# Bidirectional state-space layers with attention and experts: POOL's C products at states 1 and 6, skip sum, softplus chain and normalisation re-timed

## The edit

The second product on POOL moves from state 11 to state 6, and both are issued behind the `dbx` of a later state (4 and 9). ACT scales `xc` in place by the skip weights, two blocks in the round before and two in state 3, in place of writing `tmp`; POOL adds the result behind the product of state 6, not of state 1. PE's low projection and ACT's copy of it stand a state earlier, the cast at the end of that state. `w`, `ln`, `v` and POOL's sums of the softplus stand a state later; casts, x copies, reciprocal root, affine and POOL's normalisation move as the tables say.

```diff
-PE_LOW = 2
+PE_LOW = 1
-ACT_LOW, ACT_CAST = 3, (11, 14)
+ACT_LOW, ACT_CAST = 2, (7, 15)
-ACT_U, ACT_W, ACT_LN, ACT_V = 6, 7, 8, 9
+ACT_U, ACT_W, ACT_LN, ACT_V = 6, 8, 9, 10
-ACT_SQUARE, ACT_RSTD, ACT_AFFINE = 8, 10, 13
-ACT_X_LATE = 3
-ACT_X = {ACT_X_LATE: (0,), 9: (1, 2), 10: (3,)}
+ACT_SQUARE, ACT_RSTD, ACT_AFFINE = 8, 10, 14
+ACT_X = {3: (0,), 9: (1, 2), 11: (3,)}
-ACT_SKIP = {14: (0, 1), 15: (2, 3)}
-POOL_C = (1, 11)
-POOL_SUB, POOL_T1 = (6, 14), (8, 10)
-POOL_DELTA, POOL_DU = 11, 12
-POOL_NORM, POOL_FINAL = 13, 15
+ACT_SKIP_AHEAD, ACT_SKIP = {15: (0, 1)}, {3: (2, 3)}
+POOL_C = (1, 6)
+POOL_SKIP = 6
+POOL_C_SLOT = {4: 1, 9: 6}
+POOL_SUB, POOL_T1 = (6, 14), (9, 11)
+POOL_DELTA, POOL_DU = 12, 12
+POOL_NORM, POOL_FINAL = 14, 15
...
             def add_skip(ch):
-                k = POOL_C[0]
+                k = POOL_SKIP
                 pool.wait_ge(skip_made.sem, skip_made.at(ch.g, MC))
-                pool.wait_ge(pool_cmul_done.sem, pool_cmul_done.at(ch.g, 1))
-                nc.gpsimd.tensor_tensor(hc[:, k % 2], hc[:, k % 2], tmp[:, :, :], ALU.add).then_inc(skip_added.sem, 1)
+                pool.wait_ge(pool_cmul_done.sem, pool_cmul_done.at(ch.g, pool_products(k + 1)))
+                nc.gpsimd.tensor_tensor(hc[:, k % 2], hc[:, k % 2], xc[:, ch.half], ALU.add).then_inc(skip_added.sem, 1)
...
-                    if s - 2 in POOL_C:
-                        times_c(cur, s - 2)
-                    if s - 2 == POOL_C[0]:
-                        add_skip(cur)
+                    if s in POOL_C_SLOT:
+                        times_c(cur, POOL_C_SLOT[s])
+                        if POOL_C_SLOT[s] == POOL_SKIP:
+                            add_skip(cur)
                     prepare(s, nxt)
...
             def add_state(ch, s):
-                if s == POOL_C[0]:
+                if s == POOL_SKIP:
                     pe.wait_ge(skip_added.sem, skip_added.at(ch.g, 1))
...
+                    if s == POOL_C[0] + 2:
+                        add_state(cur, s - 2)
                     if s in PE_C_FIRST:
                         widen_c(cur, s)
-                    if s in (POOL_C[0] + 1, POOL_C[0] + 2):
+                    if s == POOL_C[0] + 1:
                         add_state(cur, s - 2)
...
+            def skip_x(ch, blocks):
+                for m in blocks:
+                    act.wait_ge(weights_loaded.sem, weights_loaded.at(ch.stage, 16 * NW))
+                    act.wait_ge(low_made.sem, low_made.at(ch.g, 1))
+                    act.wait_ge(du_ready.sem, du_ready.at(ch.g, 1))
+                    nc.scalar.mul(xc[:, ch.half, m, :], xc[:, ch.half, m, :], skip[:, ch.back, m:m + 1]
+                                  ).then_inc(skip_made.sem, 1)
...
             def read_step(ch, m):
                 if m == 0:
-                    act.wait_ge(skip_added.sem, skip_added.at(g - 1, 1))
...
+            def cast_low(ch):
+                g, half = ch.g, ch.half
                 act.wait_ge(c_ready.sem, c_ready.at(g - 1, 0))
                 nc.scalar.copy(bc_parts[:, half, :], LOWB[0:NLOW]).then_inc(split_step.sem, 1)
...
-                            if s != ACT_X_LATE:
-                                take_x(s, nn)
+                            take_x(s, nn)
...
-                        if c == 3 and s == ACT_X_LATE:
-                            take_x(s, nn)
+                            skip_x(nxt, ACT_SKIP_AHEAD.get(s, ()))
+                            skip_x(cur, ACT_SKIP.get(s, ()))
+                        if c == 3 and s == ACT_LOW:
+                            cast_low(nxt)
```

More of the change, by code:

```diff
@@ L824, in take_x @@
                     if m == 0:
-                        act.wait_ge(skip_made.sem, skip_made.at(g - 2, MC))
+                        act.wait_ge(skip_added.sem, skip_added.at(g - 2, 1))
                     act.wait_ge(conv_made.sem, conv_made.at(g, m + 1))
@@ L836, in seed @@
                         if prv is not None and prv.back:
-                            act.wait_ge(rstd_ready.sem, rstd_ready.at(prv.dir, 1))
+                            act.wait_ge(close_free.sem, close_free.at(prv.g, VAR))
                     elif m == 1:
@@ L874, in prepare @@
                 g, half, back = ch.g, ch.half, ch.back
[L875 to L879, removed]
                 for m in ACT_STEP.get(s, ())[:1]:
@@ L895, in prepare_later @@
                 g, half, back = ch.g, ch.half, ch.back
+                for n in range(2):
+                    if s == ACT_CAST[n]:
+                        act.wait_ge(split_step.sem, split_step.at(g, (2, 4)[n]))
+                        rows = slice(PARTS[n + 1], rest.stop)
+                        nc.scalar.copy(bc_parts[rows, half, :], low[rows, :]).then_inc(split_step.sem, 1)
                 for m in ACT_STEP.get(s, ())[1:]:
@@ L901, in prepare_later @@
                                          ).then_inc(v_ready.sem, 1)
[L902 to L907, removed]
             def make_decay(ch):
@@ L935, in close @@
                     nc.scalar.copy(fo[:, k, :], OUT[k]).then_inc(close_free.sem, 1 if k < KC - 1 else 1 + CLOSE - KC)
+                if ch.back and s == ACT_AFFINE:
+                    act.wait_ge(norm_step.sem, norm_step.at(ch.dir, 1))
+                    for k in range(KC):
+                        nc.scalar.activation(fo[:, k, :], fo[:, k, :], ACT.Identity, bias=ln_b[:, k:k + 1],
+                                             scale=ln_w[:, k:k + 1]).then_inc(norm_step.sem, 1)
                 if ch.back and s == ACT_SQUARE:
@@ L945, in normalise @@
                     nc.scalar.activation(rstd, VARB, ACT.Ln, bias=eps5[:, 0:1]).then_inc(close_free.sem, 1)
+                if s == ACT_RSTD + 1:
                     act.wait_ge(close_free.sem, close_free.at(ch.g, VAR))
                     nc.scalar.activation(rstd, rstd, ACT.Exp, scale=-0.5).then_inc(rstd_ready.sem, 1)
[L948 to L952, removed]
             def start(c0, c1):
@@ L965, in start @@
                         keep_low(c0)
+                        cast_low(c0)
                     prepare(s, c0)
                     prepare_later(s, c0)
+                    skip_x(c0, ACT_SKIP_AHEAD.get(s, ()))
                     if s == DS - 1:
```

## The computation

```python
xz = x @ ip
xin, z = jnp.split(xz, 2, axis=-1)
xc = silu(conv4(xin) + cb)
dbl = xc @ xp
dt, Bm, Cm = dbl[..., :16], dbl[..., 16:32], dbl[..., 32:]
delta = softplus(dt @ dw + db)
A = -exp(alog)
# for each of 16 states s, over time:
#   h = exp(delta * A[:, s]) * h + delta * xc * Bm[:, s];  y += h * Cm[:, s]
y = y + xc * Dpar
out = (y * silu(z)) @ op
# forward + backward, layer norm with ln_w and ln_b, mean of two orders, residual
```

## Baseline

| | before |
|---|---|
| median of 3 runs | 12090.0 us (12086.88 to 12092.48) |
| profiled execution, its time / its span | 12090.3 us / 12088.5 us |
| PE busy | 10981.4 us, 91% |
| VectorE (DVE) busy | 10884.6 us, 90% |
| ACT busy | 8712.2 us, 72% |
| POOL busy | 8968.5 us, 74% |
| scans (L1097) | 6994.3 us busy, 301.6 us idle ahead |
| dbx on POOL (L599) | 5907.1 us busy, x2048 |
| granted PE clock | 0.976 |

### Profiler output for the unedited kernel

How to read it: one execution, slowest core, us unless ns; L and a number is a source line. 1 busy time by engine, 2 the same in 40 slices (tenths; PEclk the granted TensorE clock), 3 DMA queues, 4 the chain that set the end, 5 groups by cost and what they waited for, 6 DMA issues and landing times. The chain is left out here.

```text
span 12088.5 us, 144834 instructions
## 1 busy us (share of the span) xinstructions
PE 10981.4 (91%) x30070; PEld 5426.6 (45%) x30070; DVE 10884.6 (90%) x11428; ACT 8712.2 (72%) x16649; POOL 8968.5 (74%) x3404
## 2 busy tenths in 40 slices
PE   7999999999999999989999999999999999977899
PEld 3444444444444444444444444444444444434577
DVE  6999999999999999989999999999999999955333
ACT  6777777877777778777777778777777778731232
POOL 5888888888888888878888888888888888820000
PEclk9999999999999999999999999999999999987999
DMA  2111111111111211111111111121111211110000
GB/s 63 49 51 47 53 57 53 52 56 56 51 50 48 60 51 54 55 50 55 49 51 48 57 56 54 52 60 50 51 50 48 62 52 54 53 32 0 4 9 10
DMA packets 446019, 578.53 MB, mean 48 GB/s; under 512 B 89504, under 2 KB 426320, under 8 KB 445152
## 3 DMA queue, kind: packets, MB, share of 16 engines
q1 hardware_dynamic: 445152, 569.40, 16.4%
HBM read 518.84 MB, written 50.38 MB: 47 GB/s over the span
## 5 line engine op out<-in xcount | busy, mean ns | idle before, releaser
L1097 DVE TENSOR_TENSOR_SCAN hs<-a_bank,dbx 128x384 f32<-128x384 f32 (+1 forms) x7936 | 6994.3, 938 | 301.6 <-ACT a_bank L974 200.0
L599 POOL TENSOR_TENSOR dbx<-du,b_wide 128x1536 f32<-128x1536 f32 x2048 | 5907.1, 2901 | 65.1 <-DVE hs L1097 48.4
L974 ACT ACTIVATE a_bank<-delta,decay 128x384 f32<-128x384 f32 x7936 | 4593.0, 581 | 1744.3 <-DVE hs L1097 1694.0
L645 PE MATMUL y_bank<-hc,ident 128*128 128x512 f32 x12288 | 5760.7, 605 | 0.0
L645 PEld LDWEIGHTS y_bank<-hc,ident 128*128 128x128 f32 x12288 | 2318.3, 193 | 2538.2 <-issue 2316.1
L1043 DVE TENSOR_TENSOR hc<-hs,c_bank 128x1536 f32<-128x1536 f32 x1792 | 3099.9, 1730 | 2.9 <-PE c_bank L631 1.6
L653 PE MATMUL prep_bank<-X,w_in 128*128 128x384 f32 x4144 | 1498.2, 495 | 196.8 <-DVE hs L1097 176.3
L540 POOL TENSOR_TENSOR hc<-hs,c_wide 128x1536 f32<-128x1536 f32 x256 | 743.8, 2905 | 1203.2 <-DVE hs L1097 1203.0
L689 PE MATMUL prep_bank<-xin,tap_diag 128*128 128x384 f32 x3120 | 1116.0, 493 | 62.7 <-ACT prep_bank L842 62.7
L631 PE MATMUL c_bank<-bc_parts,pick 112*128 112x384 bf16 x1792 | 595.8, 332 | 608.3 <-DVE hc L1043 598.5
L653 PEld LDWEIGHTS prep_bank<-X,w_in 128*128 128x128 f32 x4144 | 756.1, 191 | 821.8 <-DVE hs L1097 258.1
(11 more groups left out here) (165 smaller groups left out, 9956.2 us busy)
## 6 DMA issues: line engine op xcount, KB each, us to landing
b_wide<-bc_scratch SPq DMA_DIRECT2D x2052, 192.0 KB, 3.0
c_wide<-bc_scratch SPq DMA_DIRECT2D x256, 192.0 KB, 4.0
fwd_scratch<-fo SPq DMA_DIRECT2D x64, 384.0 KB, 2.6
fwd_in<-fwd_scratch SPq DMA_DIRECT2D x64, 384.0 KB, 3.5
res_scratch<-fo SPq DMA_DIRECT2D x32, 384.0 KB, 3.1
fwd_in<-res_scratch SPq DMA_DIRECT2D x32, 384.0 KB, 3.6
w_in<-in_L_conv_in_proj SPq DMA_DIRECT2D x9, 1024.0 KB, 5.5
bc_scratch<-low SPq DMA_DIRECT2D x129, 48.0 KB, 2.6
```

Of the source, the lines that this page charges most:

```text
L599: nc.gpsimd.tensor_tensor(dbx_buffer(cur, s)[:, :, 1:], du[:, cur.half], wide(b_wide[:, s % SLOTS, :]), ALU.mult).then_inc(dbx_ready.sem, 1)
L645: last = nc.tensor.matmul(y_bank[:, c:c + 512], ident[:, :], flat[:, c:c + 512], start=(s == 0), stop=(s == DS - 1))
L974: return nc.scalar.activation(decay_bank(n)[:, 1:1 + HALF], delta[:, ch.half, c, :], ACT.Exp, scale=decay[:, ch.back, c, s:s + 1])
L1097: nc.vector.tensor_tensor_scan(hs[:, s % 2, c, first:], decay_bank(n)[:, first:1 + HALF], dbx_buffer(cur, s)[:, c, first:], 0.0, ALU.mult, ...
```

## On the chip

The edit hardly moved the run time (-0.18%).

The changed kernel takes 12067.96 us (median of 20 runs, 12063.98 to 12073.39), the kernel before in the same comparison 12092.43 us (median of 20 runs). The ratio is 0.9982, with a 95% interval of 0.9975 to 0.9989: faster by 24 us, 0.18%, so within the 0.2% that the prediction gave a chance of 0.17. The forecast was 12030 us, 60 us faster.

What follows compares the result with a forecast made beforehand. VectorE was taken as the bound in the scan stages; 1.1 us a round won less 0.2 and 0.3 lost gives 0.6 us x 128 = 75 us, cut to 60 us: 12030 us, range 11950 to 12120.

Steps and rivals of the forecast that it cites:

- VectorE is the bound and its work is unchanged, so only waits move: Scan stages: a state takes VectorE about 5.06 us; 14 of 16 C products stay on it, so only waits can change.
- 1.1 us a round goes at states 3 and 4: VectorE's waits there go: skip sum no longer ahead of dbx of state 4, low projection a state earlier; 1.1 us removed.
- About 0.3 us is lost at state 9, to Ln beside two x copies: At state 9 ACT gets Ln, about 1.47 us, beside two x copies ahead of its second decay factor; about 0.3 us lost.
- strongest way to slower: PE stands at state 6 until the skip sum, x and ACT late; 1.5 us a round lost, 12140 us; slower 0.17.
- About 0.2 us is lost at state 13, POOL running ten full operations without slack: State 6's last scan to dbx of state 13: POOL 28.7 us against VectorE's 28.7 us, some 0.2 us lost.
- The 165 us that the forecast took from the list of waits for all there is to win: VectorE's waits for decay factors and dbx in the scan stages, 1.3 us a round, about 165 us over 128 rounds.

## Review

### Why the prediction was partly right: the direction and the gain, not the price of state 9

**Main cause.** The change is faster by only 24 us because a new wait at state 9 takes back most of what it wins. With the skip sum behind the product of state 6, PE, which runs its program in order, stands at the sum of state 6 until POOL has done it; the x projection of block 2 behind that sum comes late, ACT waits for it ahead of Ln, and VectorE waits for ACT's next decay factor, in the mean 1.29 us in a forward and 1.08 us in a backward round. With only that x projection issued ahead of the sum of state 6, the kernel took 11938.7 us in place of 12068 us: this wait costs 129 us, net of what showed elsewhere when it went. With the skip sum left out (the output then lacks that term), the kernel took 11931.84 us, which shows the sum to be what held PE.

**VectorE is the bound and its work is unchanged, so only waits move: right.** Its products and scans have the same counts and durations (1730 ns a product, 938 and 939 ns a scan), and every kernel tried changed its time by waits.

**1.1 us a round goes at states 3 and 4: right in place, a little low in size.** These states lost 1.35 us (forward) and 1.25 us (backward) before and nothing after. Putting the low projection alone back a state later cost 70 us and brought back 0.50 and 0.68 us of it, most of it at state 3, ACT waiting 112.0 us for the projection again. The wait of VectorE for POOL's `dbx` at state 4, most of 66.0 us before, stayed away. The forecast put it down to the skip sum alone, but the product of state 1 left POOL's queue ahead of that `dbx` as well; the two were not tried apart. The forecast left out what went elsewhere in the round: 0.17 us (forward) and 0.90 us (backward) at states 12 and 13, and 0.19 us (backward) at state 0. Which of the moves freed it was not tried.

**About 0.3 us is lost at state 9, to Ln beside two x copies: the term that failed.** It measured 1.29 us (forward) and 1.08 us (backward), and it wasn't ACT's own load: with the x block there in time, the same copies and Ln left 0.03 us. The forecast counted only what ACT has to run, not when the second copy's input is ready. It did name the chain, as its strongest way to slower (PE stands at state 6, x late, ACT late, 1.5 us a round), but left it out of the sum. It could have been summed from the profile before: `y_bank` has 12288 matmul records over 128 rounds of 16 states, six a state, about 0.43 us apart, 2.57 us in all; a C row takes 0.17 us and the x projection 1.29 us. Together that is 4.0 us behind the end of the skip sum, itself two POOL operations, 6.0 us, behind the last scan of state 6: some 10.0 us. ACT then has a copy, Ln and the decay factor, some 2.3 us, which makes 12.3 us. In a forward round VectorE is at state 9 after 3.41 + 5.06 = 8.5 us and wants that factor behind one scan and one product more, at 11.0 us. By this estimate it waits 1.3 us.

Six records are three matmuls of 512 columns in f32, two records each. The Trainium skill, "FP8 and Floating Point Precision", section "TensorE Precision Notes", says that true FP32 takes four passes through the array. The trace agrees: two records, 0.86 us at the 2.4 GHz level (granted clock 0.98), are about 2060 clocks, four times 512 and a little.

**About 0.2 us is lost at state 13, POOL running ten full operations without slack: hidden by the wait at state 9.** In the changed kernel VectorE waited for `dbx` once in all (16.0 us). With the x projection issued ahead of the sum of state 6, so that state 9 no longer waits, forward rounds lost 0.25 us there, at the first scan of state 13, waiting for POOL's `dbx`: the forecast had this term right for a kernel without the longer wait ahead of it.

**Not in the forecast.** State 7 of forward rounds, which has no product on VectorE to hide anything, lost 0.70 us in the mean. In 38 of the 56 rounds it was 0.38 us, where a cast of 0.51 us and an output copy of 0.48 us stand together on ACT; in the other 18 it was 1.37 us, where ACT also waits for PE's output projection, up to 1.0 us. With the cast alone moved to state 11 the mean fell to 0.32 us, but the kernel took 12068.26 us, no change, since state 9 waits for the same x block anyway: states 7 and 9 together lost 1.99 us before that move and 1.97 us after it. In backward rounds state 10 loses 0.59 us, where ACT waits 0.53 us for PE's variance and then has the seed of the convolution and a 1.47 us pass of the softplus; it stayed in every kernel tried (0.59 to 0.74 us), the one with the x block early included, so it is not part of the chain from the skip sum, and its own cause was read from the timeline only.

**The sum.** Forecast: 1.1 won and 0.5 lost, 0.6 us a round. Measured: forward rounds 0.42 us longer, backward rounds 0.72 us shorter, 0.15 us a round won in the mean, some 19 us over 128 rounds, and a first scan 6.4 us earlier. States 3 and 4 less state 9 alone give nearly that, about 0.1 us won a round. What the forecast did not hold, state 7 against states 12 and 13 in forward rounds, state 10 against states 12, 13 and 0 in backward rounds, cancels in the mean, and that is luck. The measured time lies inside the stated range, though the gain is less than half of the forecast.

### What to carry to other kernels

When a step on a side engine is put between a product and its use, look at what stands behind that use in the consumer's in-order program: the wait delays all of it, and the engine at the far end need not be the one that waits. Count the work behind the wait with the records of the trace, and move independent work ahead of the wait, as one x projection issued a state earlier was worth 129 us here. A wait that is removed ahead of a later, fixed wait is worth nothing until that one is gone: 0.38 us a forward round won at state 7 came back as 0.36 us at state 9.

### What had not been expected

The idle time that the profile counts ahead of the scans rose by 15.5 us (301.6 to 317.1) while the kernel became 24 us faster, and the scans' busy time fell by 29.8 us (6994.3 to 6964.5) at the same mean of one. VectorE's records overlap (938 ns long, 855 ns apart), so that a start which is late by less than the overlap shows as busy time, not as a wait: lists of waits alone would have said that the change loses. The lengths of rounds, from scan to scan, told the right sign. That this overlap is the whole of the 29.8 us was not shown. The 165 us that the forecast took from the list of waits for all there is to win was low: from end to end of its instructions VectorE lost 1.61 us a forward and 2.42 us a backward round before, by estimate some 258 us over 128 rounds.
